# Store order in the adjacency layer of a graph network: relation rows and reciprocal counts later in the queue

## What was changed

The store of the reciprocal counts moves from ahead of the first adjacency store to behind that of step 4, and the broadcast that reads them back to behind that of step 14. The store of the relation rows of a bank moves from ahead of the next bank's first adjacency store to behind that of its block 9 (the last bank's stays at the end). ScalarE copies the relation rows after block 6 of the next bank, not after block 4.

```diff
--- before.py
+++ after.py
@@ -725,18 +725,26 @@
                 sp.wait_ge(g_nodes, 1)
                 sp.dma_start(ndt.rearrange("(b p) f -> p b f", p=P), nodeE).then_inc(g_tab, 16)
 
-            sp.wait_ge(rc_cp, 1)
-            sp.dma_start(rc_d.rearrange("o (b p) -> (o b) p", p=P), crow[:, :]).then_inc(rc_out, 16)
-            sp.wait_ge(rc_out, 16)
-            sp.dma_start(rcB, rc_d.to_broadcast([P, NN])).then_inc(rc_out, 16)
+            def crel_out(q):
+                w = even_width(q)
+                sp.wait_ge(crel_cp, q + 1)
+                sp.dma_start(crel_d[q][:, 0:w], crel[0:NREL, q % 2, 0:w]).then_inc(crel_io[q % 2], 16)
+
             for q in range(BANKS):
                 w = even_width(q)
                 for b in range(NB):
                     s = q * NB + b
                     sp.wait_ge(adj_cp, s + 1)
                     sp.dma_start(adj_d[q][:, b, 0:w], adj[:, s % ABUF, 0:w]).then_inc(adj_io[s % ABUF], 16)
-                sp.wait_ge(crel_cp, q + 1)
-                sp.dma_start(crel_d[q][:, 0:w], crel[0:NREL, q % 2, 0:w]).then_inc(crel_io[q % 2], 16)
+                    if s == 4:
+                        sp.wait_ge(rc_cp, 1)
+                        sp.dma_start(rc_d.rearrange("o (b p) -> (o b) p", p=P), crow[:, :]).then_inc(rc_out, 16)
+                    if s == 14:
+                        sp.wait_ge(rc_out, 16)
+                        sp.dma_start(rcB, rc_d.to_broadcast([P, NN])).then_inc(rc_out, 16)
+                    if q and b == 9:
+                        crel_out(q - 1)
+            crel_out(BANKS - 1)
             with sp.If(general == 1):
                 norm_wait(sp, 1)
                 sp.dma_start(tab[1].rearrange("(b p) f -> p b f", p=P), X[:, :, :]).then_inc(g_tab, 16)
@@ -1213,7 +1221,7 @@
                     C.copy(adj[:, s % ABUF, 0:w], bank(s % 3)[:, 0:w]).then_inc(adj_cp, 1)
                     if q == 0 and b % 2 == 0 and HBANK - 1 + b // 2 < BANKS:
                         round_rows(1, HBANK - 1 + b // 2)
-                    if q and b == 4:
+                    if q and b == 6:
                         rel_rows(q - 1)
                 act.wait_ge(rel_mm, (q + 1) * NB)
                 C.copy(crelT[:, q % 2, 0:w // 2], bank(5 + q % 2)[:, 0:w // 2]).then_inc(crelT_cp, 1)
```

## What the kernel has to compute

```python
def _L1_gnn_ref(H, edge_index, W):
    src, dst = (edge_index[0], edge_index[1])
    new_H = jax.ops.segment_sum(H[src], dst, num_segments=H.shape[0])
    out = (H + new_H) @ W
    return jax.nn.relu(out)
...
x = _layernorm(x + _L1_gnn_ref(x, edge_index, L1_gnn_W), axis=-1)
```

## Baseline

| | |
|---|---|
| time, median of 3 runs | 1109.53 us (1106.13 to 1110.77) |
| profiled execution, span from the first to the last instruction (the only time of its own that the record has) | 1106.8 us |
| busy over the span: TensorE, VectorE, ScalarE | 1011.4, 908.4, 721.2 us |
| first float copy of the adjacency layer, last bf16 copy (ScalarE) | 516.64 us, 699.3 us |
| 532 to 547 us (15 us, a stretch without a bank boundary): TensorE, VectorE, ScalarE busy | 15.00, 14.59, 14.82 us |
| starts of three float copies in a row (L1210) in the first bank | 529.15, 530.16, 531.17 us |
| granted TensorE clock, 516 to 532 us and after | 0.76, then 1.00 |
| store of one step, 128 KB (96 KB in the narrow banks): issue to landing | 1.8 us (1.7 us) |

### One profiled run, no edit

The page is one execution under the profiler, slowest core; times in us unless marked ns, Lnnn a source line. Parts: engine busy times, 40 slices in busy tenths (PEclk is TensorE's granted clock), DMA queues, the critical chain, the costliest instruction groups (busy, mean ns, idle before and its releaser), DMA issues.

```text
span 1106.8 us, 28220 instructions
## 1 busy us (share of the span) xinstructions
PE 1011.4 (91%) x10463; PEld 867.9 (78%) x10463; DVE 908.4 (82%) x2226; ACT 721.2 (65%) x1559; POOL 219.2 (20%) x260
## 2 busy tenths in 40 slices
PE   3797979699999999995999989779999999999997
PEld 3343557599999999994777777669999999986775
DVE  6775999988998989987988899878787887766754
ACT  3466765555545555547899889677677677776554
POOL 4402240000000000000000000217666667620000
PEclk9899998899999999996999999899999999999998
DMA  6000020345544444412333333234444444457463
GB/s 156 1 1 1 4 67 3 110 144 153 160 137 156 145 155 157 143 46 77 104 125 125 125 112 120 86 110 141 138 135 129 130 139 128 121 185 233 149 169 115
DMA packets 79198, 128.27 MB, mean 116 GB/s; under 512 B 11147, under 2 KB 53206, under 8 KB 78828
## 3 DMA queue, kind: packets, MB, share of 16 engines
q1 hardware_dynamic: 73577, 115.20, 33.5%
q0 software_dynamic: 5056, 10.36, 3.8%
q10 hardware_dynamic: 426, 0.85, 0.3%
HBM read 101.50 MB, written 24.88 MB: 114 GB/s over the span
## 4 chain that ended last, share of the span: by engine, by line
PE 78%; DVE 11%; ACT 5%; issue 3%; DMA 3%; POOL 0%; POOLq 0%; SPq 0%; DVEq 0%; ACTq 0%
PE PS L2416 14%; PE PS L2610 14%; PE PS L2404 11%; PE PS L2593 7%; PE PS L2521 5%; PE PS L2696 5%; PE PS L2489 3%; PE PS L2496 2%; PE PS L2242 2%; PE PS L2255 2%; PE PS L2319 2%; DMA adj_d<-ring 2%; DVE vo L1584 1%; DVE ring L1580 1%; ACT X L1152 1%
## 5 line engine op out<-in xcount | busy, mean ns | idle before, releaser
L1076 ACT CAST vo<-XT 128x768 f32<-128x768 bf16 (+1 forms) x218 | 180.3, 827 | 136.7 <-PE PS L2610 64.1
L912 POOL DMA_INDIRECT XT<-tab,ring x158 | 162.9, 1031 | 109.2 <-PE PS L2610 57.7
L2416 PE MATMUL PS<-vo 128*128 128x133 f32 x1300 | 175.9, 284 | 1.1 <-DVE vo L1686 1.1
L2416 PEld LDWEIGHTS PS<-vo 128*128 128x128 f32 x1300 | 157.2, 191 | 1.2 <-issue 1.2
L2404 PE MATMUL PS<-kp,ring 128*128 128x132 bf16 x1950 | 146.1, 220 | 3.3 <-DVE ring L1554 1.8
L2610 PE MATMUL PS<-vo 128*128 128x128 f32 x984 | 132.8, 279 | 0.0
L2404 PEld LDWEIGHTS PS<-kp,ring 128*128 128x128 bf16 x1950 | 125.3, 97 | 5.5 <-DVE ring L1554 1.9
L1213 ACT CAST ring<-PS 128x512 bf16<-128x512 f32 (+1 forms) x175 | 121.3, 705 | 9.8 <-DMA adj_d<-ring 9.8
L1210 ACT CAST adjf_r<-PS 128x512 fp32r<-128x512 f32 (+1 forms) x175 | 120.3, 698 | 3.6 <-PE PS L2489 3.6
L2610 PEld LDWEIGHTS PS<-vo 128*128 128x128 f32 x984 | 118.9, 191 | 3.0 <-issue 2.4
L1562 DVE TENSOR_TENSOR XT<-iotab,XT 128x768 bf16<-128x768 bf16 (+1 forms) x218 | 119.7, 549 | 1.1 <-ACT XT L1069 1.1
(11 more groups left out here) (345 smaller groups left out, 2167.9 us busy)
## 6 DMA issues: line engine op xcount, KB each, us to landing
ring<-rows_d SPq DMA_DIRECT2D x146, 416.0 KB, 4.6
adj_d<-ring SPq DMA_DIRECT2D x100, 128.0 KB, 1.8
adj_d<-ring SPq DMA_DIRECT2D x75, 96.0 KB, 1.7
ring<-adj_d SPq DMA_DIRECT2D x11, 640.0 KB, 4.8
vo<-adj_d SPq DMA_DIRECT2D x9, 640.0 KB, 4.9
vo<-adj_d SPq DMA_DIRECT2D x8, 480.0 KB, 3.9
ring<-adj_d SPq DMA_DIRECT2D x7, 480.0 KB, 4.3
XT<-tab,ring POOLq DMA_INDIRECT x158
```

What stands on the lines that cost most here:

```text
L912: G.indirect_dma_start(far_rows[:, f % FBUF, :], None, tab[2], bass.IndirectOffsetOnAxis(ap=far_row[:, t:t + 1], axis=0)).then_inc(far_in[ ...
L1076: C.copy(ohd[:, k % 3, 0:n, :], ohb[:, k % 3, 0:n, :]).then_inc(hots_wide, 1)
L2416: T.matmul(bank(6 + b % 2)[:, 0:VW], ohd[:, k % 3, i, :], vals[:, k % 3, i, :], start=j == 0, stop=j == JN - 1).then_inc(scattered, 1)
```

## Forecast, written ahead of the run

VectorE and TensorE bound the adjacency layer at 1.01 us a step, plus waits from late stores. About 7.7 us gained at boundaries and the broadcast's 1 us gained, 1.2 us lost gave 1109.5 - 7.5 = 1102.0 us, range 1098 to 1107.

## Timing with the edit

New time over old: 0.9899, so faster.

The kernel after the change takes 1098.46 us (median of 4 runs, 1097.30 to 1100.41); the kernel before, run beside it, 1110.15 us (4 runs, 1106.13 to 1111.50). The ratio is 0.9899, 95% interval 0.9878 to 0.992: 11.2 us faster, between 8.9 and 13.5 us.

A forecast was written before the change was run, and what follows sets the result against it.

The forecast's parts named there:

- VectorE and TensorE are alike at 1.01 us a step: Adjacency layer: a step takes 1.01 us on VectorE and TensorE alike, with ScalarE about as full.
- boundary term: Six bank boundaries: the waits go; of VectorE's 9.3 us idle about 1.5 us stay, so about 7.7 us goes.
- the later copy on ScalarE needs no term of its own: Relation copy after block 6 instead of 4: the forecast sum gives it no gain or loss of its own.
- the broadcast moves nothing net: Reciprocal counts' broadcast behind step 14: about 1 us gained at the start, about 1.2 us lost at a 1.4 us wait.
- The strongest way to slower: Broadcast holds stores 6 us, step 6 copy delays TensorE 1 us in six banks: about 1114 us; slower by over 0.5%: 0.04.

## Review

### Why the prediction was right, and which of its sizes were off

**The main cause of the measured outcome.** The layer takes 175 steps, 25 in each of 7 banks; a step makes one block of the adjacency. ScalarE writes the bf16 copy of an adjacency block into one of six buffers and needs the store of six steps before to have landed. SyncE issues stores in program order, and at each of six bank boundaries it waited for the relation rows, which are ready only after step 4 of the next bank, with the finished blocks of steps 0 to 4 behind them. At the first boundary of the kernel before the first of those blocks left at 554.2 us, its buffer came back at 556.4, and ScalarE had wanted it at 555.1. That repeated six times, TensorE waited for ScalarE each time, and the six banks were 8.8 us longer than after the change (1.2 to 2.1 us each), in a layer that fell from 192.8 to 183.9 us. The prediction named this cause. Two runs show it from two sides. With the store and the copy of the relation rows moved and the reciprocal counts left in front the layer took 184.0 us and the kernel 1098.81 us, against 1108.47 us of the kernel before beside it, and the six banks were again 8.8 us shorter. With the old order of the stores and eight buffers in place of six the layer took 184.2 us and the kernel 1100.38 us, against 1109.75 us. There the six banks were 7.4 us shorter; the rest of that layer's gain, 1.2 us, is in bank 1, where the wait for a store behind the broadcast of the reciprocal counts went too.

On the queue behind this, the Trainium skill (DMA: Bandwidth & Descriptors, Queues, rings and completion order) states that each DMA engine consumes its descriptors in ring order. The trace of the kernel after is in keeping with it: the 128 KB store that came just behind the 1.6 MB broadcast let ScalarE go on only 7.15 us after its issue, where the median from issue to landing is 1.7 us. Whether the order or the shared bandwidth held it, no run here tells apart. The boundary waits were a step earlier: SyncE had not issued the stores at all.

**That VectorE and TensorE are alike at 1.01 us a step: wrong.** VectorE has slack and TensorE sets the pace. In the kernel after, while ScalarE was held back by the broadcast, VectorE started its steps 0.87 us apart (539.29, 540.16, 541.03) and then lost 0.45 us where TensorE lost 0.87. The cause and its sign do not hang on it, but the size below does.

**The size of the boundary term: 7.7 us forecast, 8.8 us measured.** The forecast took VectorE's idle time, 9.3 us, and subtracted about 1.5 us that the transposes cause (which makes 7.8, not 7.7). This is the step that was mis-sized: VectorE's idle is not what the layer loses, since VectorE runs ahead of TensorE. Even TensorE's own 7.8 us of waits, all at the six boundaries, were under it, by 1.0 us that is in no wait of TensorE. Cutting both traces at the ends of banks would have been the measure; before the change that length exists only for one side.

**That the later copy on ScalarE needs no term of its own: right.** With the stores reordered and the copy left after block 4, ScalarE waited 6.0 us for the transposes in the layer, and the six banks were 8.5 us shorter than before: the later copy adds 0.3 us. With the copy moved alone, from block 4 to 5 in the old order, the layer was 194.05 us and the time the same (ratio 0.9999); ScalarE's wait for the transposes, 6.0 us, went to 0.2 and its wait for stores rose from 9.8 to 15.0 us.

**That the broadcast moves nothing net: right, its wait too short.** The prediction had 1 us gained in front, a wait of 1.4 us at step 21, and 1.2 us lost there. Measured against a kernel that issues the broadcast behind all stores, the old place cost 1.26 us and the new one 1.08 us; the wait on ScalarE was 2.3 us, but TensorE took over only 0.9 us of it. Moving the counts alone left the time as it was (ratio 0.9985, 0.9965 to 1.0004). What the prediction missed is the spread: in one execution of that kernel the wait was 3.6 us, TensorE idled 2.1 us, its granted clock was 0.65 over the 8 us around it, and the bank was 3.1 us longer.

**The strongest way to slower (stores held up for 6 us, ScalarE late by 1 us per bank): did not happen.** The broadcast's wait came once, and behind the relation copy at step 6 TensorE did not wait for ScalarE in any bank.

**The time: 1102.0 us forecast, 1098.5 us measured, inside the range of 1098 to 1107.** The boundary term explains 1.1 us of the 3.5 us, and the broadcast 0.4 us (0.2 us lost by the forecast, 0.18 us gained in bank 1). The other 2 us are not in the layer. By the ratio the kernel gained 11.2 us (8.9 to 13.5), the traces have 9.0 us in the layer, 1.9 us ahead of it, and 0.9 us given back behind it. Of the 1.9 us, 1.3 came between 160 and 180 us, with a granted clock of 1.00 in place of 0.91 from 160 to 200 us, ahead of any instruction that moved. Over the eight kernels' traces the layer began between 505.9 and 509.9 us; in the four with the relation rows' store moved between 505.9 and 507.1, in the kernel before and the other three between 507.6 and 509.9. With one trace of each, whether the change has a hand in that stays open. The interval of the ratio holds 9.0 us as well, so part of the distance from the forecast may be chance. The cause was right, but the time is only 0.5 us inside the lower end of the range.

### What to carry to other kernels

In a queue that issues in program order, a transfer that waits for late data holds back every finished one behind it, and with a ring of n buffers the producer stops n steps after the first store that was held. Put such a store behind the step at which its data is surely ready, or deepen the ring by the steps that it is held. Here the first took 8.8 us from the layer's six banks and the second, with two more buffers, 7.4 us. Moving the wait on the engine that produces the late data does nothing as long as the store leaves at the same moment: look at when the store is issued, not at which engine shows the idle time. And size such a gain by the lengths of the stretches between common points, not by the idle time of an engine that runs ahead.

### What the runs showed of the hardware that was not expected

- The same 1.6 MB broadcast behind a steady stream of 128 KB stores held the next store, from its issue to ScalarE's next start, 7.15 us in the kernel after and about 9.1 us (534.12 to 543.23) with the counts moved alone. ScalarE's wait was 1.6, 2.3 and 3.6 us in the three kernels that have it there.
- TensorE's granted clock fell at three waits of 1.6 to 2.1 us, and the length of the wait alone did not decide. The clock went to the level of 1.2 GHz with a wait of 2.14 us and behind one of 1.59 us (both with the counts moved alone) and behind one of 1.61 us (with the relation copy after block 5). It stayed at 1.00 behind the six boundary waits of the kernel before, 1.04 to 1.48 us, but also behind one of 1.80 us in its first bank (until 527.69 us).
- Such a fall cost nearly as much as the wait itself: the bank with the wait of 1.61 us was 1.3 us longer than in the kernel before, where the wait was 1.48 us and the clock stayed up.
